# A two-layer graph attention kernel: a small product and the w loads moved, adjacency loads issued earlier

**Profiler page.** The page is one execution under the profiler, slowest core; times in us unless marked ns, Lnnn a source line. Parts: engine busy times, 40 slices in busy tenths (PEclk is TensorE's granted clock), DMA queues, the critical chain, the costliest instruction groups (busy, mean ns, idle before and its releaser), DMA issues.

```text
span 857.4 us, 21809 instructions; the slowest of 8 cores (847.3 to 857.4 us)
## 1 busy us (share of the span) xinstructions
PE 727.6 (85%) x9383; PEld 697.2 (81%) x9383; DVE 629.7 (73%) x1097; ACT 661.5 (77%) x723; POOL 159.4 (19%) x215
## 2 busy tenths in 40 slices
PE   1378899987888889999888869999899978898993
PEld 0278799887877779999877869999898978898993
DVE  3599988657576576966676476886779457999977
ACT  2477699876767679888687777989798876999962
POOL 2575411002011020111210020110202002012011
PEclk9589999999999999999999999999999999999997
DMA  8999999999999999999999999999999999999600
GB/s 136 87 79 78 88 82 87 88 86 88 87 87 86 84 87 87 87 88 87 88 86 86 84 87 87 86 84 87 87 87 85 88 87 87 86 87 88 62 2 12
DMA packets 20543, 70.99 MB, mean 83 GB/s; under 512 B 3552, under 2 KB 3680, under 8 KB 20320
## 3 DMA queue, kind: packets, MB, share of 16 engines
q0 software_dynamic: 18432, 67.12, 93.2%
q1 hardware_dynamic: 1792, 2.43, 1.1%
q10 hardware_dynamic: 224, 0.07, 0.0%
HBM read 270.66 MB, written 0.26 MB: 316 GB/s over the span
## 4 chain that ended last, share of the span: by engine, by line
DMA 43%; PE 23%; DVE 20%; ACT 8%; issue 6%; SPq 1%; POOL 0%; DVEq 0%; POOLq 0%; ACTq 0%
DMA adj_sb<-adj_t 40%; PE acc L592 22%; ACT minus_sb L731 7%; DVE plus_sb L855 4%; DVE minus_sb L848 4%; DMA w_t_sb<-w_t 3%; DVE stage L913 1%; DVE sum_part L1141 1%; DVE stage L910 1%; DVE plus L1031 1%; DVE stage L896 1%; PE acc L636 1%; DVE stage L909 1%; DVE w_pair L1127 1%; DVE stage L870 0%
## 5 line engine op out<-in xcount | busy, mean ns | idle before, releaser
L731 ACT ACTIVATE minus_sb<-u_rows,uv 128x1024 int8<-128x1024 f32 (+1 forms) x576 | 563.1, 1047 | 97.3 <-PE acc L592 83.0
L592 PE MATMUL acc<-plus,plus_sb 128*128 128x195 bf16 x4480 | 437.4, 250 | 85.0 <-DVE plus_sb L855 82.3
L592 PEld LDWEIGHTS acc<-plus,plus_sb 128*128 128x128 fp8e4 x4480 | 383.5, 98 | 109.5 <-issue 103.8
L592 PE MATMUL acc<-minus,minus_sb 128*128 128x130 f16 x4544 | 315.3, 222 | 0.0
L592 PEld LDWEIGHTS acc<-minus,minus_sb 128*128 128x128 fp8e4 x4544 | 288.5, 99 | 0.6
L848 DVE TENSOR_TENSOR minus_sb<-minus_sb,adj_sb 128x1024 int16<-128x1024 int16 x224 | 162.8, 729 | 138.4 <-DMA adj_sb<-adj_t 126.7
L855 DVE TENSOR_TENSOR plus_sb<-adj_sb,minus_sb 128x1024 int16<-128x1024 int16 x224 | 158.3, 708 | 19.9 <-PE acc L592 19.5
L408 POOL DMA_DIRECT2D adj_sb<-adj_t x112 | 58.3, 523 | 587.7 <-DVE plus_sb L855 573.9
L731 ACT ACTIVATE minus_sb<-u_rows,other_uv 128x1024 int8<-128x1024 f32 x48 | 52.0, 1143 | 17.5 <-PE acc L592 15.0
L848 DVE TENSOR_TENSOR minus_sb<-minus_sb,own_adj 128x1024 int16<-128x1024 int16 x60 | 47.4, 796 | 4.5 <-ACT minus_sb L731 4.4
L855 DVE TENSOR_TENSOR plus_sb<-own_adj,minus_sb 128x1024 int16<-128x1024 int16 x56 | 39.7, 709 | 11.6 <-PE acc L592 11.6
(11 more groups left out here) (176 smaller groups left out, 399.1 us busy)
## 6 DMA issues: line engine op xcount, KB each, us to landing
adj_sb<-adj_t POOLq DMA_DIRECT2D x112, 512.0 KB, 28.7
own_adj<-adj_t POOLq DMA_DIRECT2D x16, 512.0 KB, 16.1
x_sb<-x_rows SPq DMA_DIRECT2D x1, 1024.0 KB, 16.8
x_sb<-x_rows SPq DMA_DIRECT2D x1, 768.0 KB, 10.1
x_sb<-x_rows SPq DMA_DIRECT2D x1, 256.0 KB, 4.9
out<-stage SPq DMA_DIRECT2D x1, 256.0 KB, 3.0
a_row<-a_row ACTq DMA_DIRECT2D x1, 64.0 KB, 5.3
w_ext<-w SPq DMA_DIRECT2D x2, 16.0 KB, 15.9
```

The costliest lines, as they stand in the source:

```text
L592: ins = nc.tensor.matmul(acc[:, bank + b // per_bank, place:place + cols], masks[:, j, column:column + P], parts[:, first + j, :, :].rearr ...
L731: ins = nc.scalar.activation(rows_view(t, minus_slot(t))[:, j, :], row, ACT.Sign, bias=v)
```

**Timings so far.**

| what | before |
|---|---|
| median of 3 runs | 857.55 us |
| span of the profiled execution, slowest core | 857.4 us |
| spans of the 8 cores | 847.3 to 857.4 us |
| PE busy | 727.6 us (85%) |
| PE weight loads busy | 697.2 us (81%) |
| ACT busy | 661.5 us (77%) |
| DVE busy | 629.7 us (73%) |
| POOL busy | 159.4 us (19%) |
| moved by DMA | 70.99 MB, mean 83 GB/s |

**Task.**

```
# x [8192, 64] f32, adj [8192, 8192] int32, a0 and a1 [128, 1], w [64, 64]
def attention(h, s_row, s_col, slope):
    e = s_row[:, None] + s_col[None, :]
    e = where(e > 0, e, slope * e)
    return softmax(where(adj > 0, e, -huge), axis=1) @ h

x = layernorm(x + relu(attention(x, x @ a0[:64], x @ a0[64:], 0.2)))
h = x @ w
x = layernorm(x + elu(attention(h, h @ a1[:64], h @ a1[64:], 0.01)))
```

**Patch.** The product of w_t with a1 leaves the place ahead of all steps and stands just before the matmuls of step 1 of pass 0. The w and w_t loads leave SyncE's queue, where they follow the x loads, for ScalarE's queue, behind a_row and a1. VectorE's copies of the product into w_ext and w_wide move from step 1 to step 4, the norm from steps 4 and 8 to 8 and 11, the two w_pair copies from step 1 to step 29, and the two node sums from steps 5 and 16 to steps 18 and 21. GpSimd issues load 6 directly after load 5, and loads 7 to 17 sooner in its loop.

```diff
-WEIGHTS, NORM, KEEP_NORM, BOUND = 1, 4, 8, 15
+PROJECT_W, WEIGHTS, NORM, KEEP_NORM, W_PAIR, BOUND = 1, 4, 8, 11, 29, 15
-NODE_U, NODE_SUM, SUM_NODES = (9, 12), (5, 16), 27
+NODE_U, NODE_SUM, SUM_NODES = (9, 12), (18, 21), 27
...
             load(4)
             load(5)
+            load(6)
...
-            loads_after = {1: (6,), 2: (7,), 3: (8, 9), 4: (10, 11), 5: (12, 13), 6: (14,),
-                           7: range(15, GROUPS * BATCHES)}
+            loads_after = {1: (7, 8), 2: (9, 10), 3: (11, 12), 4: (13, 14), 5: (15, 16), 6: (17,),
+                           7: range(18, GROUPS * BATCHES)}
...
         def _(sp):
...
-            for half in range(2):
-                rows = slice(half * F, (half + 1) * F)
-                sp.dma_start(w_ext[rows, 0:F], w).then_inc(consts_loaded, 16)
-                sp.dma_start(w_t_sb[:, half, :], w_t).then_inc(consts_loaded, 16)
...
-            pe.wait_ge(consts_loaded, CONSTS)
-            nc.tensor.matmul(acc[:, OTHER, 0:2], w_t_sb[:, :, :].rearrange("k r m -> k (r m)"), a1_sb[:, :],
-                             start=True, stop=True).then_inc(w_projected, 1)
...
+                if n == 0 and s == PROJECT_W:
+
+                    pe.wait_ge(consts_loaded, CONSTS)
+                    nc.tensor.matmul(acc[:, OTHER, 0:2], w_t_sb[:, :, :].rearrange("k r m -> k (r m)"), a1_sb[:, :],
+                                     start=True, stop=True).then_inc(w_projected, 1)
...
             act.dma_start(a1_sb[:, :], a1).then_inc(consts_loaded, 16)
+            for half in range(2):
+                rows = slice(half * F, (half + 1) * F)
+                act.dma_start(w_t_sb[:, half, :], w_t).then_inc(consts_loaded, 16)
+                act.dma_start(w_ext[rows, 0:F], w).then_inc(consts_loaded, 16)
...
                         nc.vector.tensor_copy(w_wide[:, :], w_ext[0:F, F + 1:FP].to_broadcast([F, P])).then_inc(w_ready, 2)
+                    if s == W_PAIR:
+
+                        dve.wait_ge(w_ready, 2)
                         dve.wait_ge(ones_made, 2)
```

**Outcome.** Run time stayed within half a per cent, down by 0.4%.

The changed kernel takes 853.69 us (median of 6 runs, 852.93 to 855.01); the kernel before took 857.19 us beside it (6 runs, 856.41 to 858.51). The ratio is 0.996, with a 95% interval of 0.9945 to 0.9976: 3.5 us, or 0.4%, faster.

What follows compares the result with a forecast made beforehand. The prediction took the adjacency arrival rate as the bound after 25 us. Closing the hole, 3.1 us, plus up to 1 us from smaller dips gave 3.1 to 4.1; it took 3.5 us, hence 854.0 us, range 850.5 to 857.2.

Steps and rivals of the forecast that it cites:

- one hole in the adjacency stream: Loads at 60 to 65 us (share 0.40, 45 GB/s) and the next 5 us (74 GB/s): closing it gains 3.1 us.
- the stream of adjacency loads bounds the kernel: After the first 25 us, adjacency's arrival rate holds the kernel: 86 or 87 GB/s from 100 to 790 us.
- smaller dips: Dips in the load stream at 80 and 95 us, whose closing could add 1 us.
- their place behind GpSimd's multiplies: GpSimd issues loads 8 and 9 only after its multiplies, leaving the stream short from 60 us.
- compute gains nothing by itself: Compute's gains lie ahead of the load-bound part, which only waits longer; the end moves by the stream's early gain.
- Step 0: Start of compute, behind the product's 17.4 us wait for w_t and VectorE's 9.1 us wait: about 9 us sooner.
- What VectorE is relieved of: The w_pair copies and two node sums leave VectorE's busy early steps: 4.2 + 3.8 + 3.8 us.
- the last wait for a load ends at 705 us: Late in the chain: no wait for a load after 705 us, the rest being compute that starts from there.
- The rival: Cores share the rate, so a lower rate pays back the gain: stays at 857.5 us; within 0.2% had chance 0.19.

**Why the prediction was right.**

**The main cause: one hole in the adjacency stream is gone.** Before, the DMA engines of the slowest core ran at a share of 0.40 and 45 GB/s from 60 to 65 us, where the stream otherwise ran at 1.02 and 86 to 87 GB/s; after, these 5 us show 1.02 and 88 GB/s. With the loads issued sooner alone, and everything else as before, the kernel went from 852.54 to 848.33 us, 4.2 us, on a second chip; the whole change gave 3.5 us on the first, 857.19 to 853.69. On the second chip, with loads 8 and 9 held until about 65 to 70 us in the changed kernel, it took 858.18 us, and with loads 8 to 13 held until about 70 to 75 us, 863.76.

**That the stream of adjacency loads bounds the kernel: right.** The prediction read this from a flat 86 or 87 GB/s in stretches where TensorE was 85% and 95% busy. It held in every run: from 100 to 790 us all kernels moved 86 or 87 GB/s, with the hole or without it, and when the loads were held so that the mean core's stream stood dry for 9.3 us, the mean span grew by 8.8 us, though VectorE waited only 4.4 us for the late loads. What binds the stream was not tested by a run of its own. The core of the page before read 270.66 MB of HBM for 70.99 MB moved, since the adjacency is cast from four bytes to one; four times 86.5 GB/s gives an estimate of 346 GB/s read by each core. The Trainium skill, in "HBM Reference", section "Specifications (TRN2)", puts the share of one core, with both of a pair streaming, at about 358 GB/s; this estimate stands just under it. The runs show that 87 GB/s is not all that one core can move: with loads 8 to 13 held, core 3 moved 106 GB/s from 75 to 80 us, while core 2 moved 54. So the cores share a limit; whether two of them share it or all eight, the runs don't tell.

**The size: right to 0.1 us, in part by luck.** The prediction priced the hole of one core, the slowest of the profile, at 3.1 us and smaller dips at up to 1 us more, and took 3.5 us. That core, 4, lost more: over 25 to 125 us it moved 86, 75, 83 and 85 GB/s in the four stretches of 25 us, and 87, 87, 87 and 88 after the change, which is 5.7 us of stream, and its span fell by 8.1 us (857.4 to 849.3, two single executions). The time fell by less, since it is that of the slowest core, and after the change another core was the slowest. A hole priced too small and a gain of one core taken for that of the kernel offset each other. What 3.5 us does match is the mean core. Over 25 to 125 us it moves 3.5 us more of the stream than before (the four stretches of 25 us went from 86.75, 80.25, 84.75 and 84.6 GB/s to 86.9, 87.1, 87.0 and 87.5), and the last load is issued 2.6 us sooner on the mean core (783.6 for 786.2 us). Whether the missing 0.9 us is a slightly lower rate later or the scatter of single profiles stays open: the windows round to 1 GB/s, which is 1% of the stream.

**What the prediction missed: the hole belongs to some cores.** It treated the hole as the kernel's. Cores 4 and 6 had it deepest (DMA shares of 0.88 and 0.84 from 50 to 75 us), and these had the spans of 857.4 and 854.9 us; cores 1 and 7 had smaller ones (0.92 and 0.96; 852.9 and 851.0 us); cores 0, 2, 3 and 5 kept 1.00 or more and ended at 847.3 to 850.9. The time is that of the slowest core, so it fell by 3.5 us while the mean span fell by 2.5 in the profiled executions. Nor are they always the same cores: in nine runs of the kernel before on the second chip the slowest was core 0, 1, 2, 3, 4 or 5. There the loads alone took 3.0 us off the mean span (847.7 to 844.7) and 4.2 us off the time.

**Why GpSimd issued loads 8 and 9 too late: only half said.** The prediction blamed their place behind GpSimd's multiplies. The cores had that place in common, and differed in when GpSimd was let go to its first multiply: at 30.3 to 31.9 us on cores 0, 3 and 5, with spans of 847.3 to 850.9 us, at 32.4 and 32.5 on cores 7 and 1 (851.0 and 852.9), at 33.5 on core 6 (854.9) and at 35.6 on core 4 (857.4). Core 2 was let go at 25.2 us and ended at 849.5. On core 2 TensorE hardly waited for w_t (no wait for that load shows), and loads 8 and 9 left at 52.72 us, with no hole; on core 4 TensorE waited 17.4 us, and they left at 63.07. The wait of the product for w_t, in TensorE's order ahead of the transpose of the maximum, reached GpSimd through VectorE and ScalarE, and from there the stream. So either half of the change is enough: on the second chip, with the old list of loads and the rest changed, the kernel took 848.75 us, 3.8 us under the one before, with loads 8 and 9 issued at 53.4 us on its slowest core.

**That compute gains nothing by itself: right.** Step 0, the first step of pass 0, was forecast to start 9 us sooner, since VectorE would no longer wait for a maximum that stood behind the product of w_t. That wait fell from 9.1 to 0.5 us, and the first minus matmul moved from 43.7 us on the slowest core before to 30.9 us on the slowest after, partly since the last x load took 12.1 us there and 16.8 before; on the mean core it moved by 7.0 us, from 39.9 to 32.9. On the second chip the kernel with the loads alone starts it at 41.0 us on the mean core and the one with the compute alone at 32.6, and they take 848.33 and 848.75 us. The early steps end in a wait: VectorE's minus masks waited 140.1 us for loads after the change and 126.7 before. No run had the early compute with the hole left just as it was.

**What VectorE is relieved of: wrong in size, with no effect on the sum.** The prediction counted 4.2 us for the two w_pair copies and 3.8 us for each of two sums over the nodes, taken from VectorE's early steps. The copy that showed 4.2 us costs 0.19 us by itself, as both copies do in their new place. It had ended with a multiply of GpSimd (47.65 to 50.25 us), and in the changed kernel a cast in VectorE's next split, 0.42 us elsewhere, takes 4.6 us beside the same multiply (35.18 to 37.80). The wait was passed on to another instruction, not removed. The sums still take 3.7 us each; the first moved from 59.0 to 83.5 us, the second only from 91.4 to 92.6.

**That the last wait for a load ends at 705 us, and compute alone follows: true of the core read, and not of most.** The chain of core 4 before the change said so. On cores 0, 1, 2, 5 and 6 of the same execution, and on core 5 of the changed kernel, that wait ends between 790 and 797 us. The conclusion, that the end follows the stream, stood; the 152 us of compute behind it were not the rule.

**The rival, that the rate is shared among cores and a closed hole is paid back by a lower rate:** it would have left 857.5 us. Its premise holds: before the change, core 5 moved 92 and 103 GB/s from 60 to 70 us, while core 4 moved 45 and 74. The payback doesn't show. With the loads alone, all cores kept 87 GB/s from 125 to 790 us and the kernel was 4.2 us faster.

**What to carry to other kernels.**

Where a transfer stream runs at one rate whatever the engines do, look for the few microseconds in which it is dry, most of all at the start, where the issuing engine still has other work: each cost about one at the end here, and earlier compute gave nothing once the hole was closed. Look for them on every core, as the time is that of the slowest and the cores differ, and then ask what held the issuing engine: here a small product in TensorE's queue held a maximum, the maximum held GpSimd, and GpSimd held the loads. Issue loads ahead of such waits wherever their buffers are free.

**What the runs showed of the hardware.**

**A wait of VectorE that looks like work.** GpSimd's multiply and VectorE's copy ended together. VectorE in the kernel before, core 4:

```profile
45.99 4.52 DVE L1127 COPY w_pair<-w_ext 64x66 f32<-64x66 f32 x2
```

GpSimd there:

```profile
47.06 0.61 POOL L452 CAST plus<-stage 128x520 bf16<-128x520 f32 x1
47.65 2.60 POOL L436 TENSOR_TENSOR adj_sb<-x_sb,a_row 128x1152 f32<-128x1152 f32 x1
```

And VectorE in the changed kernel, core 5, where the multiply starts at 35.18 us:

```profile
33.53 4.57 DVE L864 CAST minus<-stage 128x520 f16<-128x520 f32 x1
...
46.24 0.41 DVE L864 CAST minus<-stage 128x520 f16<-128x520 f32 x1
```

The same cast takes 0.41 us where GpSimd doesn't hold it up. The Trainium skill, in "SBUF — State Buffer", section "Who interferes with whom", says that copies and casts of VectorE can contend with GpSimd for a shared pair of ports, and that the later one to issue blocks until the other is done. The trace agrees with the blocking: both long instructions end within 0.4 us of a multiply of 2.6 us. That they last 4.3 and 4.6 us, longer than that multiply, fits that they also waited for the shorter instructions of GpSimd ahead of it; no run here isolates it.

**The same small load behind large ones and beside them.** w_t comes in two loads of 16 KB. Issued behind the x loads from SyncE, the slower of the two took 21.7 to 26.4 us to land on seven cores, and 7.6 us on core 2. From ScalarE's queue it took 8.1 to 17.3 us on the eight cores.

**A core moves more while others are dry.** With all cores at work each moved 86 or 87 GB/s over the long stretches. With loads 8 to 13 held, core 3 moved 106 GB/s from 75 to 80 us while core 2 moved 54, both at a DMA share that is full as soon as loads are there (1.06 for core 3; it is 1.02 at 87 GB/s). So a full DMA share doesn't tell that a core's DMA engines set the rate.

**Two chips.** The same kernel before took 857.19 us on one chip and 852.54 on the other; the gain was 3.5 us on the first for the whole change, and 4.2 and 3.8 us on the second for its halves. Times of different chips were not compared here.
